# A vision tower kernel: the first group's preparation and the last group's finish rewritten, and another choice of the states that are summed apart

## Chip, cores and metric

The kernel runs on one core of a Trainium2 chip. The metric is the device time of one execution in microseconds (us), the median of three runs, and a ratio is the time of the changed kernel against the kernel before.

## What is computed

Eight sequences go through one layer of a tower. First the long convolution kernel of a diagonal state space model is worked out (heads 256, states 64, length 256) from x; the result k is the input of the rest. Then comes a Mamba block with its normalisations, then a mixture of eight experts with two experts per token and a capacity. The parts that matter here, cut from the reference:

```python
xz = x @ in_proj_w.T
x_inner, z = jnp.split(xz, 2, axis=-1)
xc = silu(causal_conv(x_inner, conv_w) + conv_b)          # 4 taps, per channel
x_dbl = xc @ x_proj_w.T                                    # dt (1), B (16), C (16)
dt = softplus(x_dbl[..., :1] @ dt_proj_w.T + dt_proj_b)
h  = exp(dt * A) * h + dt * B_t * xc                       # 16 states, a scan over 256 times
y  = sum_n h[n] * C_t[n] + D * xc
y  = y * silu(z)
o  = y @ out_proj_w.T + x
o  = layernorm(o) * ln_gamma + ln_beta
h1 = o + k;  xt = layernorm(h1);  logits = xt @ w_g;  top 2 of 8 experts
```

In between x of this block is the normalised k, and D is `skip_d` in the kernel.

## The kernel before

Three blocks follow one another, with a barrier of all engines between them: "states" (k, and the class token), "mamba" (eight groups, one per sequence) and "experts" (routing, then eight experts). The change is in "mamba" and in the first instructions of "experts".

In "mamba" every engine runs a program of its own, tied to the others by semaphores. A group g has 16 turns, one per state n. In turn n an engine does its `scan` part of group g, then a slice of `finish` for group g-1 and a slice of `project` for group g+1 (`steps`, lines 586 to 604). Group 0 is projected alone ahead of all turns, and group 7 is finished alone after all turns: these two stretches I call the front and the tail. Groups 1 to 6 run in a loop of three rounds with two groups each. Which slice belongs to which turn stands in the table `TURNS` (line 567).

The `scan` part, per turn: POOL multiplies dtx by B (`bx_of`, line 708, two instructions); PE transposes bx to channels (line 1042); ACT makes the decay factors (`da_of`, line 801, four instructions); DVE scans (`scan_of`, line 931, four instructions) and PE transposes the result back (line 1060) into bank 4 (first half of the times, c=0) and bank 5 (c=1). Then the products with C are summed into `yt`. For c=0 DVE does that (`add_of`, line 946). For c=1 the list `APART` (line 572) decides: for a state n in it, ACT copies bank 5 times C into `cy` (`cy_of`, line 820) and POOL adds it to `yp` (`yp_of`, line 716, two turns later than the scan, the first of the list excepted, which ACT writes straight into `yp`); for a state not in it, DVE does a second addition in turn n+1. State 0 is copied by ACT (line 810). `merge` adds `yp` to `yt`.

`project` for a group: statistics of k_in (line 912), rstd on POOL, xn (line 921), PE transposes, the in-projection in four units xin0, xin1, z0, z1 (line 1094), which ACT copies out of bank 6 (z through silu, line 857), the convolution `cv` with tap 0 on POOL (line 742, two instructions for each half of the channels) and taps 1 to 3 on DVE (line 973, six instructions for each half), its silu `xc` (line 854), x_dbl (line 1100), |v| and relu(v) (lines 871, 872), then softplus in steps: `uu` (ACT, 876), `ww` (POOL, 748), `lw` (ACT, 881) beside `absv` (DVE, 982) and `relv` (POOL, 752), `dt` (DVE, 986), `dtx` (POOL, 755), and its transpose (1122, copied at 886). ACT loads another function table around the silu operations (line 65).

`finish` for a group: merge (POOL, 761), transposes of yt (PE, 1137), yg (DVE, 996), the gate (POOL, 764), the out-projection (PE, 1145), o (DVE, 1002), statistics, rstd on POOL (696, 698), normalising o (921), two operations with ln_bc and one with k_res on POOL (771 to 773), statistics of h1, xt (921), its transpose, the logits (1160, 895). SP issues every load and store. In "experts" DVE begins with some constants and then the top values and indices of 17 tiles (lines 1340, 1343).

## Time and profile before

| | us |
|---|---|
| median of 3 runs | 1066.34 |
| lowest and highest | 1064.77, 1066.77 |
| the profiled execution | 1066.48 |
| its span, first to last instruction | 1064.7 |
| busy: PE, DVE, ACT, POOL | 766.9, 849.0, 506.1, 685.5 |
| mean granted TensorE clock, share of full | 0.888 |

The span is 1.8 us shorter than the profiled execution's own time; the rest lies around the instructions. Busy shares are averages over the three blocks, so a stretch is to be read by itself: the first scan begins at 156.58 us, and the last addition of the last group ends at 731.4 us.

### The profile page before, as it was taken

To read this page: it belongs to the slowest core of one execution; us is meant where nothing else is said; L and a number is where in the kernel's file an instruction comes from. 1 tells how busy PE (TensorE), PEld (TensorE's weight loads), DVE (VectorE), ACT (ScalarE), POOL (GpSimd) and SP (SyncE) were. 2 spreads that over 40 slices of the span, in tenths; PEclk is the share of its full clock that TensorE was granted. 3 is DMA by queue.
4 is the path that set the end of the run, shared out by engine and by line. 5 is a ranking of instruction groups with operands and counts; after the bars stand their busy time and mean duration, and the time that the engine had idled before them with its cause. 6 is when DMAs were issued, how large, how long until landed. Compare 5 with 4: busy or idle time off the path is not lost. (4 is left out here: it accounts for less than half of the span.)

```text
span 1064.7 us, 18935 instructions
## 1 busy us (share of the span) xinstructions
PE 766.9 (72%) x5998; PEld 687.3 (65%) x5998; DVE 849.0 (80%) x1456; ACT 506.1 (48%) x1140; POOL 685.5 (64%) x734
## 2 busy tenths in 40 slices
PE   0545537777687687687686787764238999999998
PEld 0545326666575575576576666653128999999998
DVE  7996229999999999999999999995496655665652
ACT  2101246766757657557566667651005433344431
POOL 4863145775975865947757758773327577777773
PEclk9995659899998998988998988987558999999999
DMA  4011100000001001001001000000204333424320
GB/s 139 3 39 42 41 0 30 0 2 23 29 1 51 3 0 49 1 10 40 3 10 40 1 30 10 2 21 0 98 23 127 111 100 123 137 86 134 100 66 29
DMA packets 36565, 46.62 MB, mean 44 GB/s; under 512 B 14119, under 2 KB 27325, under 8 KB 36227
## 3 DMA queue, kind: packets, MB, share of 16 engines
q1 hardware_dynamic: 29570, 33.07, 9.6%
q0 software_dynamic: 6912, 12.66, 3.9%
q8 instruction: 27, 0.44, 0.2%
q14 instruction: 56, 0.45, 0.1%
HBM read 33.57 MB, written 11.81 MB: 43 GB/s over the span
## 5 line engine op out<-in xcount | busy, mean ns | idle before, releaser
L931 DVE TENSOR_TENSOR_SCAN hs<-da,h,bank 128x256 f32<-128x256 f32 x512 | 339.4, 724 | 10.6 <-PE bank L1042 8.9
L1060 PE MATMUL bank<-ident,hs 128*128 128x128 f32 x1024 | 157.0, 300 | 104.4 <-DVE yt L946 104.0
L801 ACT ACTIVATE da<-dt,neg_a 128x256 f32<-128x256 f32 x512 | 215.3, 503 | 0.7 <-DVE hs L931 0.4
L1060 PEld LDWEIGHTS bank<-ident,hs 128*128 128x128 f32 x1024 | 126.3, 154 | 133.2 <-DVE hs L931 113.4
L708 POOL TENSOR_SCALAR bx<-dtxt,bc 128x512 f32<-128x512 f32 x256 | 185.2, 738 | 12.8 <-ACT dtxt L886 6.0
L1042 PE MATMUL bank<-ident,bx 128*128 128x128 f32 x1024 | 150.9, 297 | 3.3 <-POOL bx L708 3.2
L1611 PE MATMUL bank<-w2s,hts 128*112 128x256 f32 x1152 | 139.3, 281 | 0.0
L1042 PEld LDWEIGHTS bank<-ident,bx 128*128 128x128 f32 x1024 | 132.5, 156 | 6.1 <-POOL bx L708 3.4
L1611 PEld LDWEIGHTS bank<-w2s,hts 128*112 128x112 f32 x1152 | 135.3, 175 | 0.1
L716 POOL TENSOR_TENSOR yp<-yp,cy 128x512 f32<-128x512 f32 x80 | 102.2, 1278 | 31.1 <-ACT cy L820 30.9
L1596 PE MATMUL bank<-xes,w1s 128*128 128x306 f32 (+1 forms) x768 | 116.3, 312 | 4.4 <-DVE xes L1437 4.4
L1596 PEld LDWEIGHTS bank<-xes,w1s 128*128 128x128 f32 x768 | 115.0, 191 | 4.5 <-issue 4.5
L820 ACT ACTIVATE cy<-bank,bc 128x512 f32<-128x512 f32 x80 | 54.8, 685 | 118.1 <-PE bank L1060 118.1
L946 DVE SCALAR_TENSOR_TENSOR yt<-bank,bc,yt 128x512 f32<-128x512 f32 x152 | 107.9, 727 | 0.3 <-PE bank L1060 0.3
L1458 DVE TENSOR_TENSOR hts<-ht,hts 128x336 fp32r<-128x336 f32 (+1 forms) x128 | 77.2, 634 | 29.1 <-ACT ht L1309 28.3
L1308 ACT ACTIVATE hts<-bank 128x336 fp32r<-128x336 f32 (+1 forms) x128 | 56.3, 440 | 63.9 <-PE bank L1596 56.9
L1094 PE MATMUL bank<-xnt,win 128*128 128x256 f32 x256 | 72.1, 432 | 19.5 <-ACT zs L857 17.0
L1535 POOL DMA_INDIRECT out<-eo,idx x48 | 50.6, 1055 | 52.0 <-DVE eo L1469 45.5
L1469 DVE SCALAR_TENSOR_TENSOR eo<-bank,wslot,acc 112x256 f32<-112x256 f32 x48 | 22.7, 481 | 69.1 <-PE bank L1611 55.0
L1522 POOL DMA_INDIRECT xr<-xt_scr,idx x48 | 52.4, 1091 | 33.0 <-issue 30.8
L1094 PEld LDWEIGHTS bank<-xnt,win 128*128 128x128 f32 x256 | 52.6, 214 | 31.1 <-ACT zs L857 19.1
L973 DVE SCALAR_TENSOR_TENSOR cv<-xin,par,cv 128x256 f32<-128x256 f32 x96 | 62.4, 690 | 10.2 <-POOL cv L742 9.0
(230 smaller groups left out, 1157.8 us busy)
## 6 DMA issues: line engine op xcount, KB each, us to landing
w<-in_c_fc SPq DMA_DIRECT2D x8, 1024.0 KB, 5.3
w<-in_c_proj SPq DMA_DIRECT2D x8, 1024.0 KB, 5.9
...
```

The costliest lines, as they stand in the source:

```text
L708: g_.tensor_scalar(bx[:, n % 4, c, :], dtxt[:, s, c, :], bc[:, s, c, n + 1:n + 2], 1.0, ALU.mult, ALU.mult).then_inc(bx_ready, 1)
L716: g_.tensor_tensor(yp[:, s, :], yp[:, s, :], cy[:, i % 2, :], ALU.add).then_inc(yp_added, 1)
L801: ins = a(da[:, n % 4, k, :], dt[:, s, k, :], ACT.Exp, scale=neg_a[:, k, n:n + 1])
L931: ins = v.tensor_tensor_scan(hs[:, n % 2, k, :], da[:, n % 4, k, :], bank[2 * (n % 2) + k // 2][:, (k % 2) * GT:(k % 2 + 1) * GT], h0[:, k ...
L946: v.scalar_tensor_tensor(yt[:, s, c, :], bank[4 + c][:, :], scale, yt[:, s, c, :], ALU.mult, ALU.add)\
L973: ins = v.scalar_tensor_tensor(cv[:, k, :], xin[:, k, 1 + tap:1 + tap + GT], conv_w[:, k, tap:tap + 1], cv[:, k, :], ALU.mult, ALU.add)
L1042: last = nc.tensor.transpose(b[:, i * GT + c * P:i * GT + (c + 1) * P], bx[:, n % 4, c, k * P:(k + 1) * P], ident[:, :])
L1060: last = nc.tensor.transpose(bank[4 + c][:, k * P:(k + 1) * P], hs[:, n % 2, k, c * P:(c + 1) * P], ident[:, :])
L1094: last = mm(P_BANK[:, i * GT:(i + 1) * GT], win[:, j, cols], xnt[:, j, :], start=(j == 0), stop=(j == KL - 1))
L1458: v.tensor_tensor(hts[:, 1, f, HALVES[h]], ht[:, i % 4, 0:n], hts[:, 0, f, HALVES[h]], ALU.subtract)\
L1596: last = mm(bank[2 + i % 4][:, 0:n], w1s[:, w, j, f * P:(f + 1) * P], xes[:, x, j, HALVES[h]], start=(step == 0), stop=(step == len(produc ...
L1611: product = mm(bank[6 + m % 2][0:SLOT_P, 0:L], hts[:, x, f, m * SLOT_P:(m + 1) * SLOT_P], w2s[:, w, f, :], start=(step == 0), stop=(step = ...
```

## The change

1. `APART` is another list of eleven states. It no longer has 4, 8, 12 and 15, and has 2, 6, 10 and 14 instead. It holds for all eight groups.
2. Front: the second half of k_in (c=1) is loaded by ACT's queue instead of SP's. z0 and z1 are copied without silu, ahead of the second half of xc, and their silu is done in place in turn 1 of the first group, with two table loads of its own. uu, ww, lw, absv, relv, dt and dtx are done in two halves, relv and dtx on DVE instead of POOL.
3. Tail: merge and gate go from POOL to DVE, the gate in halves. The transposes of yt write to banks 0 and 1, c=0 ahead of the merge; the out-projection writes to banks 7 and 6 and takes the halves in turn. The normalisation of o, ln_bc and k_res become two operations on DVE per half: (o - mean) * gamma, then times rstd plus `cv`, where `cv` = beta + k_res is made early on POOL.
4. The top values and indices of 15 of the 17 tiles are found in the tail; "experts" keeps two. `top` and `topi` are allocated for the whole kernel.

The diff, cut to its core:

```diff
@@ mamba: tables @@
-APART = (1, 3, 4, 5, 7, 8, 9, 11, 12, 13, 15)
+APART = (1, 2, 3, 5, 6, 7, 9, 10, 11, 13, 14)
@@ sync: load @@
-        for c in range(CH):
+        for c in range(1 if at_front(g) else CH):
@@ gpsimd: project @@
+            if at_front(g):
+                pool.wait_ge(u_half, 1)
+                g_.tensor_scalar(ww[:, half(0), :], uu[:, half(0), :], 1.0, 1.0, ALU.add, ALU.mult).then_inc(one_u_half, 1)
+                pool.wait_ge(u_ready, 1)
+                g_.tensor_scalar(ww[:, half(1), :], uu[:, half(1), :], 1.0, 1.0, ALU.add, ALU.mult).then_inc(one_u_ready, 1)
+                return
...
-        if n == turn["rel"]:
...
-            g_.tensor_tensor(dtx[:, :, :], dt[:, s, :, :], xc[:, s, :, :], ALU.mult).then_inc(dtx_ready, 1)
+            if not at_front(g):
+                g_.tensor_tensor(dtx[:, :, :], dt[:, s, :, :], xc[:, s, :, :], ALU.mult).then_inc(dtx_ready, 1)
@@ gpsimd: finish @@
-        if n == turn["merge"]:
+        if n == turn["merge"] and at_end(g):
+            pool.wait_ge(copied_k, 16 * (g + 1))
+            pool.wait_ge(xc_ready, 2 * (g + 1))
+            g_.tensor_tensor(cv[:, 0:CH, :], ln_bc[:, 1:2, :].broadcast_to([P, CH, L]), k_res[:, s, :, :], ALU.add)\
+                .then_inc(kb_ready, 1)
...
-        if n == turn["gate"]:
+        if n == turn["gate"] and not at_end(g):
...
-        if n == turn["h1"]:
+        if n == turn["h1"] and not at_end(g):
@@ gpsimd: flush @@
+            yp_of(g, s, NS - 2)
@@ scalar: ahead of the turns @@
+    for b in range(NB):
+        src = k_scr.rearrange("(u hb) (q b c) (s a) -> u b c (hb q) s a", u=2, q=4, b=NB, s=8)
+        src = src[1, b, 0:1, :, :, :].rearrange("c r s a -> (c r) s a")
+        act.dma_start(k_in[:, 1, b * NA:(b + 1) * NA], src).then_inc(ld_k, 16)
@@ scalar: scan @@
+        if first and n == 1:
+            table_set(SET_SILU)
+            act.wait_ge(pu_took, NPU)
+            a(zs[:, 0, :, :], zs[:, 0, :, :], ACT.Silu)
+            table_set(SET_EXP_LN)
@@ scalar: project @@
+        if at_front(g) and n == FRONT_Z:
+            table_set(SET_SILU)
+            act.wait_ge(conv_ready, 1)
+            a(xc[:, s, half(0), :], cv[:, half(0), :], ACT.Silu).then_inc(xc_ready, 1)
+            for kk in range(2):
+                unit(f"z{kk}")
+                a(zs[:, s, half(kk), :], P_BANK[:, :].rearrange("p (k t) -> p k t", k=2), ACT.Copy).then_inc(pu_took, 1)
+            act.wait_ge(conv_ready, 2)
+            a(xc[:, s, half(1), :], cv[:, half(1), :], ACT.Silu).then_inc(xc_ready, 1)
+        if n == turn["silu"][0] and not at_front(g):
...
-            if n != turn["silu"][kk]:
+            if n != turn["silu"][kk] or at_front(g):
...
+            if at_front(g):
+                act.wait_ge(absv_ready, 2 * kk + 2)
+                a(uu[:, half(kk), :], absv[:, half(kk), :], ACT.Exp, scale=-1.0).then_inc((u_half, u_ready)[kk], 1)
+        if n == turn["u"] and not at_front(g):
...
+            if at_front(g):
+                act.wait_ge(one_u_half, 1)
+                a(lw[:, half(0), :], ww[:, half(0), :], ACT.Ln).then_inc(lnw_half, 1)
+                act.wait_ge(one_u_ready, 1)
+                a(lw[:, half(1), :], ww[:, half(1), :], ACT.Ln).then_inc(lnw_ready, 1)
@@ vector: project @@
+        if n == turn["fix"] and at_front(g):
+            for kk in range(2):
+                hk, last = half(kk), kk == 1
+                dve.wait_ge((one_u_half, one_u_ready)[kk], 1)
+                ins = v.scalar_tensor_tensor(absv[:, hk, :], ww[:, hk, :], -1.0, uu[:, hk, :], ALU.add, ALU.subtract)
+                ins.then_inc(dve_front, 1)
+                dve.wait_ge(dve_front, 4 * kk + 1)
+                v.tensor_tensor(relv[:, hk, :], relv[:, hk, :], absv[:, hk, :], ALU.subtract).then_inc(dve_front, 1)
+                dve.wait_ge((lnw_half, lnw_ready)[kk], 1)
+                dve.wait_ge(dve_front, 4 * kk + 2)
+                v.tensor_tensor(dt[:, s, hk, :], lw[:, hk, :], relv[:, hk, :], ALU.add).then_inc(dve_front, 1)
+                dve.wait_ge(dve_front, 4 * kk + 3)
+                v.tensor_tensor(dtx[:, hk, :], dt[:, s, hk, :], xc[:, s, hk, :], ALU.mult).then_inc(dve_front, 1)
+            dve.wait_ge(dve_front, 8)
+            dve.sem_inc(w_fix, 1)
+            dve.sem_inc(rel_fixed, 1)
+            dve.sem_inc(dt_ready, 1)
+            dve.sem_inc(dtx_ready, 1)
+            return
@@ vector: finish @@
+    def merge_end(g, s):
+        dve.wait_ge(y1_added, NY1 * (g + 1))
+        dve.wait_ge(yp_added, NYP * (g + 1))
+        v.tensor_tensor(yt[:, s, 1, :], yt[:, s, 1, :], yp[:, s, :], ALU.add).then_inc(merged, 1)
+    def gate_end(g, s):
+        for kk in range(2):
+            dve.wait_ge(tu_ready, NTU * g + kk + 1)
+            for i in range(2):
+                k = 2 * kk + i
+                ins = v.scalar_tensor_tensor(yg[:, k, :], xc[:, s, k, :], par[:, k, 7:8], END_BANKS[kk][:, i * GT:(i + 1) * GT],
+                                             ALU.mult, ALU.add)
+            ins.then_inc(tu_dve, 1)
+        for kk in range(2):
+            dve.wait_ge(tu_dve, NTD * g + kk + 1)
+            v.tensor_tensor(yg[:, half(kk), :], yg[:, half(kk), :], zs[:, s, half(kk), :], ALU.mult).then_inc(end_gate, 1)
+    def top_of(tiles):
+        dve.wait_ge(tu_act, NTA * (GROUPS - 1))
+        for j in tiles:
+            ins = v.max(top[:, j, :], logits[:, j, :])
+        ins.then_inc(end_top, 1)
+    def sum_end(g, s):
+        dve.wait_ge(copied_x, 16 * (g + 1))
+        dve.wait_ge(tu_ready, NTU * g + 3)
+        for c in range(CH):
+            ins = v.tensor_tensor(o[:, c, :], END_OUT[c][:, 0:L], x_res[:, s, c, :], ALU.add)
+        ins.then_inc(tu_dve, 1)
+        dve.wait_ge(tu_dve, NTD * (g + 1))
+        stats(1, o, dve_t, DVE_T_STEPS * g + 1, mvt_ready)
+        dve.wait_ge(mvt_ready, 2 * g + 1)
+        for c in range(CH):
+            v.scalar_tensor_tensor(o[:, c, :], o[:, c, :], mv[1][:, c, 0:1], ln_bc[:, 0, :], ALU.subtract, ALU.mult)\
+                .then_inc(end_step, 1)
+        dve.wait_ge(h1_stored, 16 * g)
+        dve.wait_ge(kb_ready, 1)
+        dve.wait_ge(rstdt_ready, 2 * g + 1)
+        for c in range(CH):
+            dve.wait_ge(end_step, c + 1)
+            ins = v.scalar_tensor_tensor(h1[:, c, :], o[:, c, :], rstd[1][:, c:c + 1], cv[:, c, :], ALU.mult, ALU.add)
+        ins.then_inc(h1_ready, 1)
+    def index_of(tiles):
+        dve.wait_ge(end_top, 1)
+        for j in tiles:
+            v.max_index(topi[:, j, :], top[:, j, :], logits[:, j, :])
...
     def finish(g, s, n):
+        if at_end(g):
+            early = [*range(2 * (GROUPS - 1)), 16]
+            if n == turn["yg"][0]:
+                merge_end(g, s)
+                gate_end(g, s)
+                top_of(early)
+            if n == turn["o"]:
+                sum_end(g, s)
+            if n == turn["stats3"]:
+                dve.wait_ge(h1_ready, g + 1)
+                stats(1, h1, dve_t, DVE_T_STEPS * g + 2, mvt_ready)
+            if n == turn["xt"]:
+                dve.wait_ge(rstdt_ready, 2 * g + 2)
+                dve.wait_ge(xt_stored, 16 * g)
+                for c in range(CH):
+                    norm(1, xt, h1, c).then_inc(xt_ready, 1)
+                index_of(early)
+            if n == NS - 1:
+                dve.sem_inc(turn_ends, 1)
+            return
@@ tensor: to_time, c == 1 @@
-                wait(pe, cy_ready, NAP * g)
+                wait(pe, y1_added, NY1 * g)
@@ tensor: finish @@
+    def ygt_end(g, s):
+        pe.wait_ge(y0_added, NS * (g + 1))
+        for c in range(CH):
+            if c == 1:
+                pe.wait_ge(merged, g + 1)
+            for kk in range(2):
+                for i in range(2):
+                    k = 2 * kk + i
+                    last = nc.tensor.transpose(END_BANKS[kk][:, i * GT + c * P:i * GT + (c + 1) * P],
+                                               yt[:, s, c, k * P:(k + 1) * P], ident[:, :])
+                if c == 1:
+                    last.then_inc(tu_ready, 1)
+    def out_end(g, s):
+        pe.wait_ge(pu_took, NPU * (g + 1))
+        wait(pe, tu_act, NTA * g)
+        for kk in range(2):
+            pe.wait_ge(end_gate, kk + 1)
+            for c in range(CH):
+                for k in (2 * kk, 2 * kk + 1):
+                    last = mm(END_OUT[c][:, 0:L], yg[:, k, c * P:(c + 1) * P], wout[:, k, :],
+                              start=(k == 0), stop=(k == KD - 1))
+        last.then_inc(tu_ready, 1)
     def finish(g, s, n):
+        if at_end(g):
+            if n == 1:
+                ygt_end(g, s)
+                out_end(g, s)
@@ experts, vector @@
-    for j in range(NT):
+    for j in (14, 15):
...
-    for j in range(NT):
+    for j in (14, 15):
```

How the list changes the order, at two places. POOL in the loop, from the gate of turn 3 on (bx is the product with B, cv tap 0, yp the sum apart; ISA and REGISTER_ALU rows carry waits and counts). Before:

```order
L764 TENSOR_TENSOR yg<-yg,zs 128x1024
L46 ISA
L739 ISA
L742 TENSOR_SCALAR cv<-xin,par 128x256 x2
L46 ISA
L708 TENSOR_SCALAR bx<-dtxt,bc 128x512 x2
L739 REGISTER_ALU
L742 TENSOR_SCALAR cv<-xin,par 128x256 x2
L46 ISA
L708 TENSOR_SCALAR bx<-dtxt,bc 128x512 x2
L714 ISA
L716 TENSOR_TENSOR yp<-yp,cy 128x512
```

And now:

```order
L793 TENSOR_TENSOR yg<-yg,zs 128x1024
L46 ISA
L755 ISA
L758 TENSOR_SCALAR cv<-xin,par 128x256 x2
L46 ISA
L724 TENSOR_SCALAR bx<-dtxt,bc 128x512 x2
L730 ISA
L732 TENSOR_TENSOR yp<-yp,cy 128x512
L755 REGISTER_ALU
L758 TENSOR_SCALAR cv<-xin,par 128x256 x2
L46 ISA
L724 TENSOR_SCALAR bx<-dtxt,bc 128x512 x2
```

An addition to yp, that of state 2, now stands between bx and the second pair of tap 0.

DVE at the front, from the convolution to the first scan. Before:

```order
L973 SCALAR_TENSOR_TENSOR cv<-xin,par,cv 128x256 x12
L982 SCALAR_TENSOR_TENSOR absv<-ww,uu 128x1024
L986 TENSOR_TENSOR dt<-lw,relv 128x1024
L931 SCALAR_TENSOR_TENSOR hs<-da,h,bank 128x256 x4
L912 BN_STATS st<-k_in 128x6 x2
```

And now:

```order
L1030 SCALAR_TENSOR_TENSOR cv<-xin,par,cv 128x256 x12
L1042 SCALAR_TENSOR_TENSOR absv<-ww,uu 128x512
L1045 TENSOR_TENSOR relv<-relv,absv 128x512
L1048 TENSOR_TENSOR dt<-lw,relv 128x512
L1050 TENSOR_TENSOR dtx<-dt,xc 128x512
L1042 SCALAR_TENSOR_TENSOR absv<-ww,uu 128x512
L1045 TENSOR_TENSOR relv<-relv,absv 128x512
L1048 TENSOR_TENSOR dt<-lw,relv 128x512
L1050 TENSOR_TENSOR dtx<-dt,xc 128x512
L988 SCALAR_TENSOR_TENSOR hs<-da,h,bank 128x256 x4
```

Two wide operations have become eight of half the width, and relv and dtx have come over from POOL.

## Rows read from the trace of the kernel before

**Rows 1.** Windows: stretch, length, busy us of PE, PEld, DVE, ACT, POOL; PEclk, DMA share, GB/s

```profile
105.90:156.60 50.70, 21.54 (x68) 14.12 (x69) 9.50 (x21) 16.52 (x32) 11.50 (x14) 0.60 0.08 22
156.60:729.00 572.40, 422.45 (x2722) 359.42 (x2720) 557.69 (x920) 363.14 (x783) 406.69 (x458) 0.91 0.05 17
729.00:763.40 34.40, 13.25 (x44) 9.96 (x44) 8.08 (x21) 1.47 (x3) 10.44 (x11) 0.57 0.04 15
```

**Rows 2.** Timeline, SP, first load: start, us, engine, line, tiles, count

```profile
106.03 5.16 SPq L630 DMA_DIRECT2D k_in<-k_scr  x8
```

**Rows 3.** Timeline, DVE, first group; in brackets idle time before it and what ended it

```profile
112.76 0.75 DVE L912 BATCH_NORM_STATS2 st<-k_in 128x6 f32<-128x256 f32 x2 [16.40 <-DMA k_in<-k_scr]
```

**Rows 4.** Windows, the stretch in which xn and k_in are copied

```profile
115.80:118.90 3.10, 2.41 (x8) 1.71 (x8) 0.05 (x1) 0.69 (x2) 0.00 (x0) 0.50 0.45 169
```

**Rows 5.** Timeline, ACT, first group's silu part

```profile
130.34 0.63 ACT L854 ACTIVATE xc<-cv 128x512 f32<-128x512 f32 x1 [1.40 <-DVE cv L973]
131.03 0.60 ACT L857 ACTIVATE zs<-bank 128x512 f32<-128x512 f32 x1
131.65 1.28 ACT L65 ACT_TABLE_LOAD   x1
```

**Rows 6.** Timeline, first group's dt and dtx

```profile
142.73 1.06 ACT L881 ACTIVATE lw<-ww 128x1024 f32<-128x1024 f32 x1 [1.16 <-POOL ww L748]
...
144.04 2.34 POOL L752 TENSOR_TENSOR relv<-relv,absv 128x1024 f32<-128x1024 f32 x1 [1.34 <-DVE absv L982]
146.49 1.23 DVE L986 TENSOR_TENSOR dt<-lw,relv 128x1024 f32<-128x1024 f32 x1 [2.53 <-POOL relv L752]
147.79 2.34 POOL L755 TENSOR_TENSOR dtx<-dt,xc 128x1024 f32<-128x1024 f32 x1 [1.42 <-DVE dt L986]
```

**Rows 7.** Timeline, ACT, turns 0 to 2 of the first group

```profile
160.43 1.27 ACT L810 ACTIVATE yt<-bank,bc 128x512 f32<-128x512 f32 x2 [1.85 <-PE bank L1060]
164.36 0.60 ACT L838 ACTIVATE xnt<-bank 128x512 f32<-128x512 f32 x1 [2.66 <-PE bank L1083]
```

**Rows 8.** Timeline, DVE, conv of the first group

```profile
127.59 2.71 DVE L973 SCALAR_TENSOR_TENSOR cv<-xin,par,cv 128x256 f32<-128x256 f32 x6 [1.75 <-POOL cv L742]
```

**Rows 9.** Timeline, DVE, conv in turns 3 and 4 of group 3

```profile
385.49 1.39 DVE L946 SCALAR_TENSOR_TENSOR yt<-bank,bc,yt 128x512 f32<-128x512 f32 x2
386.78 3.33 DVE L973 SCALAR_TENSOR_TENSOR cv<-xin,par,cv 128x256 f32<-128x256 f32 x6
...
393.25 4.96 DVE L973 SCALAR_TENSOR_TENSOR cv<-xin,par,cv 128x256 f32<-128x256 f32 x6
```

**Rows 10.** Timeline, POOL, the same turns

```profile
390.30 1.08 POOL L742 TENSOR_SCALAR cv<-xin,par 128x256 f32<-128x256 f32 x2 [2.28 <-ACT xin L847]
...
396.61 1.32 POOL L716 TENSOR_TENSOR yp<-yp,cy 128x512 f32<-128x512 f32 x1 [0.98 <-ACT cy L820]
```

**Rows 11.** Timeline, last group's tail, all engines

```profile
730.69 0.75 DVE L946 SCALAR_TENSOR_TENSOR yt<-bank,bc,yt 128x512 f32<-128x512 f32 x1 [0.27 <-PE bank L1060]
...
733.79 1.26 POOL L761 TENSOR_TENSOR yt<-yt,yp 128x512 f32<-128x512 f32 x1
...
739.36 2.34 POOL L764 TENSOR_TENSOR yg<-yg,zs 128x1024 f32<-128x1024 f32 x1 [4.31 <-DVE yg L996]
...
741.84 6.40 PE L1145 MATMUL bank<-wout,yg 128*128 128x256 f32 x16 [3.48 <-POOL yg L764]
...
749.91 0.25 DVE L917 BATCH_NORM_AGGREGATE mv<-st 128x2 f32<-128x6 f32 x2
...
751.36 0.73 DVE L921 TENSOR_SCALAR o<-o,mv,rstd 128x256 f32<-128x256 f32 x2 [1.21 <-POOL rstd L698]
...
756.15 0.75 DVE L912 BATCH_NORM_STATS2 st<-h 128x6 f32<-128x256 f32 x2 [4.05 <-POOL h L773]
```

**Rows 12.** Timeline, DVE, start of the routing

```profile
764.23 1.54 DVE L1340 MAX8 top<-logits 128x8 f32<-128x8 f32 x17
...
768.25 0.19 DVE L1345 TENSOR_TENSOR ee<-top 128x17 f32<-128x17 f32 x1
```

More of the change, by code:

```diff
@@ L609, in apart, with at_front, pu_index, at_end @@
                 eng.sem_inc(waits_apart, 1)
-            def pu_index(name):
-                return P_UNITS.index(name)
+            def at_front(g):
+                return isinstance(g, int) and g == 0
+            def pu_index(name, g=None):
+                return (FRONT_UNITS if at_front(g) else P_UNITS).index(name)
+            END_BANKS = (bank[0], bank[1])
+            END_OUT = (bank[7], bank[6])
+            def at_end(g):
+                return isinstance(g, int) and g == GROUPS - 1
+            def half(kk):
+                return slice(2 * kk, 2 * kk + 2)
             def tu_taken(name, who):
@@ L748, in project @@
                         g_.tensor_scalar(ww[:, :, :], uu[:, :, :], 1.0, 1.0, ALU.add, ALU.mult).then_inc(one_u_ready, 1)
-                    if n == turn["rel"]:
+                    if n == turn["rel"] and not at_front(g):
                         pool.wait_ge(w_fix, g + 1)
@@ L982, in project @@
                         v.scalar_tensor_tensor(absv[:, :, :], ww[:, :, :], -1.0, uu[:, :, :], ALU.add, ALU.subtract).then_inc(w_fix, 1)
-                    if n == turn["dt"]:
+                    if n == turn["dt"] and not at_front(g):
                         dve.wait_ge(lnw_ready, g + 1)
@@ L1139, in finish @@
                         last.then_inc(tu_ready, 1)
-                    if n == turn["out"]:
+                    if n == turn["out"] and not at_end(g):
                         pe.wait_ge(tu_dve, NTD * g + 2)
```

28 lines of the change are left out of this document (15 added, 13 removed).

## The prediction

> **What bounds the kernel now.** I read the busy times by stage first [rows 1]. From the first to the last scan DVE is busy for 557.69 of 572.40 us, and no other engine comes near (PE 422.45): the middle lasts as long as DVE's instructions. At the front (50.7 us) and in the tail (34.4 us) no engine is busy for even half the time, so there a chain of single operations sets the end. The change shortens these two chains, and in the middle it moves DVE's and POOL's work without making it less. Then I read the timeline of the front [rows 2 to 7], of turns 3 and 4 of a middle group [rows 8 to 10], and of the tail and what follows it [rows 11, 12]. The sum is made against the profiled execution, 1066.48 us, which stands 0.14 us above the median of the runs. About 0.2% (2.1 us) is what a measurement of this kernel can tell from no change.
>
> **Front, the load.** SP issues eight loads of k_in one behind the other, 5.16 us from 106.03 [rows 2]; the statistics begin at 112.76 [rows 3], 1.57 us behind the last issue. With four on each queue the last issue ends 2.58 us earlier. ACT is idle there. I take -2.4 us, as its first issue may be slower than SP's; the bounds are 0, if the data and not the issuing is the limit, and -2.6. Against the data as limit speaks that the copies a little later keep the DMA engines busy 0.45 of a stretch and move 169 GB/s in it [rows 4], while 256 KB in 6.7 us are 39. The Trainium skill (DMA: Bandwidth & Descriptors, Issuing engines are not separate DMA queues) says that a second issuing engine saves only the sequencer's time to initiate, which is usually small against the transfer. By "usually small" this term would be near 0. In the rows here issuing is 5.16 of the 6.73 us.
>
> **Front, the order of z and xc.** ACT waits 1.40 us for the convolution's second half, does xc in 0.63, then z1 at 131.03 [rows 5]. Now z1, which PE has finished only about then, comes first and xc behind it. x_dbl needs both, and between them PE has nothing to do. This costs one operation, +0.6 us (bounds 0, if z1 comes earlier, and +0.7).
>
> **Front, softplus.** ACT is free for Ln 1.16 us before it starts at 142.73 [rows 6]. From 142.73 to the end of dtx at 150.13 the chain is absv, relv (2.34 on POOL), dt (1.23), dtx (2.34). Now the first half's ww is made while PE and ACT still work on the second half of v, and so are its absv and relv. Ln of the first half can start at about 141.3 and takes some 0.6. Then come six operations on DVE in a row, of half width. A whole-width one takes 1.23; for a half I take 0.70 with its wait. That is 141.95 + 6 x 0.70 = 146.15, against 150.13: -3.9 us (bounds -3.0, at 0.85 each, and -4.5). Ln of the second half is hidden under the first two of them.
>
> **Front, the late silu.** The silu of z in turn 1 costs ACT two table loads of 1.28 [rows 5] and about 1.06, together 3.6 us. ACT has idle stretches of 1.85 and 2.66 us ahead of and behind the copies of state 0 [rows 7]. These copies, which PE's next transposes wait for, start 1.8 us later, at 162.2, and end at 163.5, ahead of 164.36, where ACT waited anyway. So 0 (bounds 0 and +1.7, rival D). Queued behind it on ACT are da of state 3 and the copy of xnt; both have the same cover.
>
> Front together: -2.4 + 0.6 - 3.9 = -5.7 us.
>
> **Tail.** (a) Merge. DVE adds state 15's first half at 730.69 and POOL's merge ends at 735.05 [rows 11], behind ACT's copy and POOL's addition. Now state 15 is not apart: DVE adds its second half too (385.49: two such take 1.39 [rows 9], so 0.70) and merges in 0.70; the end is near 732.75, -2.3 us. (b) From the merge to the end of the out-projection are 13.2 us now (735.05 to 748.24), of which POOL's gate is 2.34 and PE 6.40 [rows 11]. PE stays: 16 passes at half clock. Ahead of it remain the c=1 transposes of half the channels (0.65), four yg operations (1.75) and half a gate (0.70), with waits 3.2 instead of 6.8: -3.6 us. (c) From 748.24 to the statistics of h1 at 756.15 are 7.9 us: o and its statistics up to 750.16 (2.0 with two operations for one), then rstd with 1.20, then three POOL operations, for which DVE waits 4.05 us [rows 11]. Now the centring lies under the wait for rstd, and two operations (0.9) follow it: 2.0 + 1.2 + 0.9 = 4.1, -3.8 us. The early cv on POOL lies under DVE's additions. (d) The rest up to the logits stays. (e) Routing: from 764.23 to 768.25 [rows 12] DVE finds top values and indices of 17 tiles; 0.6 of it is the small operations ahead. Of the 3.4 left 15/17 go: -2.9 us (15 index pairs lie under the last transposes and logits, 15 top values under the out-projection; uncovered they would cost these 2.9 again). Tail together: -2.3 - 3.6 - 3.8 - 2.9 = -12.6 us (bounds -11 and -14, by PE's clock in (b), which was at 0.57 of full, 1.2 GHz for most of it [rows 1]).
>
> **Middle.** DVE has as many additions as before: in turns 3, 7, 11 and 15 one goes, in 5, 9, 13 and 0 one comes, 0.70 each. Three things don't cancel. In turn 3 the convolution also waits for tap 0, which POOL ends some 0.2 us before the second addition would have ended, so only 0.25 of the 0.70 is seen (+0.4). DVE's six operations with two inputs in SBUF take 2.71 us when POOL is idle [rows 8], 3.33 beside one pair of bx, and 4.96 in turn 4 [rows 9] beside yp of states 3 and 4, the last of which meets the last of them [rows 10]. State 2's yp now stands between bx and tap 0, in time beside turn 3's convolution: +1.0. State 4's yp is gone from turn 4: -1.0. State 6's yp now comes before turn 8's xt instead of beside it: -0.5 to +0.5. The Trainium skill (GPSIMD Engine Reference, Key points) says that GpSimd shares its SBUF interfaces with VectorE and contends with DVE instructions that have two SBUF inputs; by that alone the middle would be unchanged, since the count of yp is; the rows say that what counts is which operations meet. I take 0 for seven groups, with bounds of -5 and +5 (0.7 per group each way). POOL's order puts tap 0 and bx behind yp of state 2, where POOL was idle for 2.28 us [rows 10], which covers its 1.3.
>
> **Sum.** 1066.48 - 5.7 - 12.6 + 0 = 1048.2 us.
>
> **Rivals.**
> A, the middle gains: conv of turn 3 has mostly ended when yp of state 2 runs, and turn 4 keeps its -1.0. 7 x 0.7 = 5: 1043.2. For it: three of the six operations of turn 3 ran clear of POOL. Against: POOL is free at 388.0, in the middle of them.
> B, the middle loses: yp of state 2 costs its full 1.3, xt another 0.5 and the loop's way back to its start, which the second addition in turn 15 helped to hide, 0.6. Some 0.7 x 7: 1053.2.
> C, the second queue gives nothing, since the two share what limits the issue or the data: 1050.6. [rows 4] speak against it.
> D, the late silu holds up the first turns: were ACT held for twice 1.28 us by each load, the insertion is 6.2 us against 4.5 of idle time, +1.7, 1049.9. Against it: one load takes 1.28 [rows 5], and the rows hold no second span beside it; they do not show what ACT does right behind it. The Trainium skill (ScalarE: Activation LUTs, What ACT_TABLE_LOAD costs) counts a drain with each load, about 2.66 us for a switch, which would be this rival.
> E, slower: cy of state 2 comes a turn late. ACT makes it behind four da operations, POOL waits for it with tap 0 and bx queued behind, and the second convolution starts late by yp and tap 0, 1.32 + 1.08 = 2.4, with 1.0 in turn 3 on top: 3.4 x 7 = 23.8, so 1072.0. It decides from 2.6 us per group (18.3 / 7). Against it: ACT's instructions take 363 of the middle's 572 us and POOL was idle at just this place.
>
> **Numbers.** Forecast 0.52, A 0.18, B 0.15, C 0.09, D 0.03, E 0.03. The range takes in A to D and the bounds of the front and the tail, not E nor all bounds at once: 1042.0 to 1054.5. Faster by over 0.2%: 0.96; within 0.2%: 0.01; slower: 0.03.
>
> **What would show it.** The load: eight issues in two queues and the statistics near 110.3. The front: x_dbl behind the second xc, the last half of dtx ending near 144.4, and the first scan near 150.9, 5.7 earlier. Late silu: no wait of DVE in turns 1 and 2 of the first group. Middle: from first to last scan as long as before (570 us), turn 3 longer, turn 4 shorter, 3.3 us with one addition and 3.9 with two. Tail: from the last scan to the logits 9.7 us shorter, the top values of two tiles. I am wrong if the middle changes by more than 5 us, if DVE waits for PE or POOL in turns 3 to 5, or if the front's gain is under 3 us.

## The result, and the profile after

The changed kernel takes 1052.09 us (median, 1048.68 to 1054.27) against 1066.26 before: ratio 0.9867, 95% interval 0.9833 to 0.9900. Measured twice more it gave 1050.01 us (0.9836, 0.9814 to 0.9859) and 1051.47 us (0.9873, 0.9848 to 0.9899). It is faster by 14 to 18 us, and slower by 2 to 4 us than forecast (1048.2). The profiled execution is one of the longer ones, 1054.05 us with a span of 1052.2; it stands 2.0 us above the first median.

Stage by stage, in the two profiled executions (the marks are the first instruction of the first and the last scan, the first DVE instruction of the experts, the operations `ee` and `far` of the routing):

| stretch | before | after | change | forecast |
|---|---|---|---|---|
| start to first scan | 156.58 | 151.87 | -4.7 | -5.7 |
| first to last scan | 569.89 | 572.66 | +2.8 | 0 |
| last scan to the experts' first DVE instruction | 37.02 | 27.50 | -9.5 | -9.7 |
| from there to `ee` | 4.76 | 1.84 | -2.9 | -2.9 |
| `ee` to `far` | 19.53 | 18.52 | -1.0 | 0 |
| `far` to the end | 276.90 | 279.85 | +2.9 | 0 |

The windows of the changed kernel for the three stretches that answer to [rows 1] (columns as there):

```profile
105.90:151.87 45.97, 22.34 (x68) 14.68 (x69) 12.47 (x27) 16.63 (x34) 6.89 (x12) 0.85 0.09 24
151.87:724.50 572.63, 429.51 (x2714) 370.53 (x2712) 551.51 (x916) 367.75 (x787) 410.16 (x458) 0.88 0.05 17
724.50:752.00 27.50, 13.67 (x52) 10.46 (x52) 16.69 (x76) 1.47 (x3) 4.63 (x7) 0.70 0.05 19
```

DVE is busy for 551.51 us of the middle's 572.63, where it was for 557.69 of 572.40: it stands idle for 21.1 us instead of 14.7. (The middle of [rows 1] runs 2.5 us past the start of the last scan; cut there it is 555.2 of 569.9, idle for 14.7 as well.) The granted clock of the middle fell from 0.91 to 0.88. DVE is the tail's largest engine now, with 16.69 of 27.5 us.

The front, in the timeline of all engines (start, length, engine, line, operation, tiles; in brackets the idle time before it and what ended it):

```profile
110.27 0.75 DVE L969 BATCH_NORM_STATS2 st<-k_in 128x6 f32<-128x256 f32 x2 [14.15 <-DMA k_in<-k_scr]
...
123.83 3.78 PE L1244 MATMUL bank<-xnt,win 128*128 128x256 f32 x8 [0.69 <-ACT xin L886]
...
128.30 1.99 PE L1244 MATMUL bank<-xnt,win 128*128 128x256 f32 x8 [0.69 <-ACT zs L893]
...
131.59 1.89 PE L1250 MATMUL bank<-xc,wxp 128*33 128x256 f32 x8 [1.30 <-ACT xc L895]
...
136.73 1.13 PE L1258 MATMUL bank<-xdt,dtw 1*128 1x256 f32 x4 [1.66 <-ACT relv L920]
...
137.93 0.69 DVE L1042 SCALAR_TENSOR_TENSOR absv<-ww,uu 128x512 f32<-128x512 f32 x1 [10.11 <-POOL ww L764]
...
144.39 0.69 DVE L1050 TENSOR_TENSOR dtx<-dt,xc 128x512 f32<-128x512 f32 x1
...
145.57 1.09 PE L1272 MATMUL bank<-ident,dtx 128*128 128x128 f32 x4 [5.58 <-DVEq L1055]
...
151.87 2.66 DVE L988 TENSOR_TENSOR_SCAN hs<-da,h,bank 128x256 f32<-128x256 f32 x4 [6.79 <-PE bank L1192]
```

The statistics begin 2.5 us earlier than in [rows 3]. Then the unit z0 takes 3.78 us on PE, the next unit, z1, 1.99: the same 8 passes, first at 1.2 and then at 2.4 GHz. x_dbl starts at 131.59; in the kernel before the copy of z1, behind which it starts, ended at 131.63 [rows 5]. Nothing of the 2.5 us is left. From there DVE's eight halves run much as forecast, the last dtx starting at 144.39, and PE's transposes follow 0.49 us behind its end, released by DVE's queue of counts.

ACT, the late silu in turn 1 of the first group:

```profile
153.90 1.28 ACT L65 ACT_TABLE_LOAD   x1
155.19 1.06 ACT L864 ACTIVATE zs<-zs 128x1024 f32<-128x1024 f32 x1
156.26 1.28 ACT L65 ACT_TABLE_LOAD   x1
157.56 1.27 ACT L844 ACTIVATE yt<-bank,bc 128x512 f32<-128x512 f32 x2
```

Each load stands for 1.28 us, and the next operation starts 0.01 to 0.02 us behind its end. The first three turns of the first group take 3.62, 3.56 and 3.21 us, as before. The Trainium skill (ScalarE: Activation LUTs, What ACT_TABLE_LOAD costs) adds a drain of about 1.38 us to each switch; it doesn't show between these rows.

Group 3's convolution in turns 3 and 4, DVE and then POOL, which answer to [rows 9, 10]:

```profile
384.88 4.68 DVE L1030 SCALAR_TENSOR_TENSOR cv<-xin,par,cv 128x256 f32<-128x256 f32 x6 [0.34 <-POOL cv L758]
...
392.70 3.47 DVE L1030 SCALAR_TENSOR_TENSOR cv<-xin,par,cv 128x256 f32<-128x256 f32 x6
```

```profile
384.82 1.52 POOL L724 TENSOR_SCALAR bx<-dtxt,bc 128x512 f32<-128x512 f32 x2
386.31 1.44 POOL L732 TENSOR_TENSOR yp<-yp,cy 128x512 f32<-128x512 f32 x1
388.47 1.52 POOL L758 TENSOR_SCALAR cv<-xin,par 128x256 f32<-128x256 f32 x2 [0.72 <-ACT xin L886]
```

Turn 3's six operations now wait 0.34 for tap 0 and take 4.68 (3.33 before), beside bx and the yp of state 2 (1.44); turn 4's take 3.47 (4.96 before). In other groups turn 8 has a wait that was not there; all engines in group 2:

```profile
335.29 2.07 PE L1258 MATMUL bank<-xdt,dtw 1*128 1x256 f32 x4 [0.61 <-ACT relv L920]
...
337.28 1.97 PE L1210 MATMUL bank<-ident,hs 128*128 128x128 f32 x8
...
338.44 0.75 DVE L1003 SCALAR_TENSOR_TENSOR yt<-bank,bc,yt 128x512 f32<-128x512 f32 x1 [0.64 <-PE bank L1210]
```

PE runs at half clock here (eight transposes in 1.97; at full clock in group 3 they take 1.10), and DVE waits 0.64 us for them.

The tail, answering to [rows 11]:

```profile
728.65 1.60 DVE L1003 SCALAR_TENSOR_TENSOR yt<-bank,bc,yt 128x512 f32<-128x512 f32 x2 [0.84 <-PE bank L1210]
...
730.29 0.69 DVE L1069 TENSOR_TENSOR yt<-yt,yp 128x512 f32<-128x512 f32 x1
...
734.17 5.91 PE L1297 MATMUL bank<-wout,yg 128*128 128x256 f32 x16 [2.02 <-DVE yg L1082]
...
740.19 0.76 DVE L1096 TENSOR_TENSOR o<-bank,x_res 128x256 f32<-128x256 f32 x2 [4.53 <-PE bank L1297]
...
743.80 0.88 DVE L1109 SCALAR_TENSOR_TENSOR h<-o,rstd,cv 128x256 f32<-128x256 f32 x2 [0.76 <-POOL rstd L714]
...
744.72 0.75 DVE L969 BATCH_NORM_STATS2 st<-h 128x6 f32<-128x256 f32 x2
```

The merge ends at 730.98, 6.45 us behind the start of the last scan (8.58 before). From there to `o` are 9.2 us (13.2 before), from `o` to the statistics of h1 4.5 (7.9 before), and from these to the experts 7.3 (7.3).

The start of the routing, answering to [rows 12]:

```profile
752.78 0.62 DVE L1518 MAX8 top<-logits 128x8 f32<-128x8 f32 x2
...
753.86 0.19 DVE L1523 TENSOR_TENSOR ee<-top 128x17 f32<-128x17 f32 x1
...
754.18 0.44 DVE L1525 TENSOR_TENSOR oh<-iota,ef 128x272 f32<-128x272 f32 x1
...
754.66 0.30 DVE L1527 CAST ohb<-oh 128x272 bf16<-128x272 f32 x1
...
757.05 2.17 POOL L1676 TENSOR_SCALAR w1s<-w 128x1024 fp32r<-128x1024 f32 x2 [2.34 <-DMA w<-in_c_fc]
```

The top values of two tiles take 0.62 us. `oh` takes 0.44 us and `ohb` 0.30. Before they took 1.17 and 1.02, with POOL scaling `w1s` for 2.23 us beside them; now that POOL operation starts at 757.05, behind both.

### The profile page after: what moved, and what is told of

Its sections match the earlier page's. It is cut to its first block and busy times, and to the rows that moved or that the text cites. A ratio compares the mean times of both kernels' runs of the same rounds, so it can differ in the third digit from the quotient of the medians.

```text
span 1052.2 us, 18953 instructions
## 1 busy us (share of the span) xinstructions
PE 777.7 (74%) x5998; PEld 701.2 (67%) x5998; DVE 850.4 (81%) x1468; ACT 511.1 (49%) x1145; POOL 678.9 (65%) x729
## 5 line engine op out<-in xcount | busy, mean ns | idle before, releaser
L1210 PE MATMUL bank<-ident,hs 128*128 128x128 f32 x1024 | 165.2, 310 | 111.8 <-DVE yt L1003 108.6
L1210 PEld LDWEIGHTS bank<-ident,hs 128*128 128x128 f32 x1024 | 132.6, 159 | 141.5 <-DVE hs L988 117.4
L1192 PE MATMUL bank<-ident,bx 128*128 128x128 f32 x1024 | 158.3, 307 | 3.9 <-POOL bx L724 3.9
L1192 PEld LDWEIGHTS bank<-ident,bx 128*128 128x128 f32 x1024 | 139.9, 162 | 6.5 <-issue 3.8
L1244 PE MATMUL bank<-xnt,win 128*128 128x256 f32 x256 | 66.8, 407 | 3.1 <-ACT xin L886 1.8
L1707 POOL DMA_INDIRECT acc<-out,idx x48 | 58.5, 1219 | 13.5 <-issue 13.5
```

Source lines behind the costliest of these rows:

```text
L1192: last = nc.tensor.transpose(b[:, i * GT + c * P:i * GT + (c + 1) * P], bx[:, n % 4, c, k * P:(k + 1) * P], ident[:, :])
L1210: last = nc.tensor.transpose(bank[4 + c][:, k * P:(k + 1) * P], hs[:, n % 2, k, c * P:(c + 1) * P], ident[:, :])
L1244: last = mm(P_BANK[:, i * GT:(i + 1) * GT], win[:, j, cols], xnt[:, j, :], start=(j == 0), stop=(j == KL - 1))
```

## The experiments

Twelve runs, four at a time; the ratio is to the kernel before on the same chip. As executions of one kernel lie up to 11 us apart (17 of the kernel before: 1060.62 to 1070.39; six of list_2_14: 1040.99 to 1052.08), each profile is read by stretches, and stretches that share code are put together over kernels.

**The list of before in the changed kernel** (old_list; `to_time` waits on `cy_ready` again).

```diff
-APART = (1, 2, 3, 5, 6, 7, 9, 10, 11, 13, 14)
+APART = (1, 3, 4, 5, 7, 8, 9, 11, 12, 13, 15)
```

> The changed kernel with the list APART of before (its front, tail and routing stay). State 15 is apart again, so ACT's copy and POOL's yp stand ahead of the merge once more. Theory: the 2.8 us that the changed kernel lost between first and last scan come from the list (yp of state 2 beside turn 3's convolution, and tap 0 behind it). Then first to last scan is 569.9 again, turn 3 is 7.1 and turn 4 is 8.1 us with no wait for tap 0, and the tail is some 2 us longer: about 1051 to 1053 in all, the same as the changed kernel within 1 us. Rival: the loss comes from TensorE's granted clock, which was low for 134 us of this stretch instead of 103, whatever the list: then first to last scan stays at 572.7.

Measured: 1049.25 us, ratio 0.9839 (0.9821 to 0.9857). Its profiled execution is the fastest of its six, with 562.8 us from first to last scan, 7 less than the kernel before with the same list. The turns are as the theory had them: 7.30 and 7.60 us for turns 3 and 4, and no wait for tap 0. The rival falls, as the stretch did not stay at 572.7. The whole was nearly 2 us below the theory's 1051 to 1053, and one profile can't carry the size of the loss; where the 7 us lie is told with the table of turns. The tail is 30.5 us for 27.5:

```profile
719.01 1.26 POOL L732 TENSOR_TENSOR yp<-yp,cy 128x512 f32<-128x512 f32 x1 [5.77 <-ACT cy L854]
720.23 1.26 POOL L785 TENSOR_TENSOR cv<-ln_bc,k_res 128x512 f32<-128x512 f32 x1
720.37 1.66 DVE L1069 TENSOR_TENSOR yt<-yt,yp 128x512 f32<-128x512 f32 x1 [2.42 <-POOL yp L732]
```

The merge waits for POOL's yp of state 15 and then takes 1.66 us beside POOL's cv, where it takes 0.69 in the changed kernel.

**The list of before, 15 replaced by 14** (list_14).

```diff
-APART = (1, 2, 3, 5, 6, 7, 9, 10, 11, 13, 14)
+APART = (1, 3, 4, 5, 7, 8, 9, 11, 12, 13, 14)
```

> The changed kernel with the list of before in which only 15 is replaced by 14: (1,3,4,5,7,8,9,11,12,13,14). Theory (the list alone makes the middle's loss, at states 2 to 10): first to last scan about 570 to 571, the tail as in the changed kernel (27.5 us from last scan to the first DVE instruction of the experts), so 2 us faster than the changed kernel, about 1050. Rival (four states apart in a row, 11 to 14, make POOL or ACT late, or the clock makes the loss): DVE waits in turns 14 to 1 and the time is that of the changed kernel or more.

Measured: 1047.69 us, ratio 0.9805 (0.9779 to 0.9830); 569.5 us from first to last scan, tail 27.5. The theory holds for the stretches and the rival falls; by the median it is 4.4 us faster than the changed kernel, where 2 were expected.

**The changed front alone** (front_only: `at_end` is never true, old list, all 17 tiles in the experts).

> The kernel before with the changes of the front alone (second queue, z order, halves on DVE, late silu), old list, old tail, all 17 tiles in the experts. Theory: first scan 4.7 us earlier (151.9), first to last scan 569.9, the rest as before: 1061.6, minus 4.7. Rival: the front's gain is partly given back in turns 1 and 2 of the first group by the late silu (rival D of the prediction): first group's turns 1 and 2 longer by 1 us or more.

Measured: 1061.34 us, ratio 0.9947 (0.9929 to 0.9965), so 5.7 us, give or take 2. The first scan is at 150.17, 6.4 earlier; turns 0 to 2 of the first group are as before. The rival falls.

**The second queue alone** (two_queues).

```diff
-                    for c in range(CH):
+                    for c in range(1 if (isinstance(g, int) and g == 0) else CH):
```

and ACT issues the four loads of c=1, as in the change.

> The kernel before with one edit: the four loads of k_in's second half are issued by ACT's queue. Theory: the statistics begin 2.5 us earlier (110.3), but TensorE's clock rises at its own time (before at 126.1 us), so the unit z0 that ran at full clock in 1.99 us now starts near 123.8 and takes 3.78 at half clock; 1.8 of the 2.5 us are given back and the first scan comes only 0.5 to 1.0 us earlier: 1065.7. Rival: the clock rises with the work, 2.5 us earlier too; the first scan comes 2.5 us earlier: 1064.0.

Measured: 1065.56 us, ratio 0.9987 (0.9972 to 1.0003). The statistics begin at 110.31 as both said, and neither holds for what follows: in this execution three of the four units ran at full clock, and the first scan came at 152.71, 3.9 earlier. The gain of the kernel, 1.4 us, can't be told from 0.7 or from 2.5. Inconclusive.

**The changed kernel once more** (after_again).

> The changed kernel unaltered, once more. The same code between first and last scan took 562.8 to 572.4 us in the profiles of the kernels before, front_only, two_queues and old_list, so one profile says little of the list. Theory (the list costs 2 to 3 us, the rest of the scatter is TensorE's clock): ratio to before 0.9865, median about 1052, so 3 us above old_list and 5 above list_14. Rival (the list costs nothing, the first measurement fell on slow executions): ratio 0.984 or less, within 1 us of old_list.

Measured: 0.9836 with 1050.01 us, which was the rival's ratio, and 0.9873 in the third measurement below: the three straddle both. What decides is the table of turns further on. PE's z0 and the second half of dtv in this profile:

```profile
124.01 1.99 PE L1244 MATMUL bank<-xnt,win 128*128 128x256 f32 x8 [0.69 <-ACT xin L886]
...
135.12 1.13 PE L1258 MATMUL bank<-xdt,dtw 1*128 1x256 f32 x4 [1.66 <-ACT relv L920]
```

z0 takes 1.99 here, 3.78 in the profile above; the front's code is the same.

**The changed tail and list without the front** (tail_only: `at_front` is never true, one load queue, no late silu).

> The changed kernel with the front of before: one load queue, silu of z in the front, whole-width softplus with relv and dtx on POOL. New list, new tail, routing with two tiles. Theory: front parts and tail parts add up, the front being worth 5 to 6 us: some 5.5 us slower than the changed kernel, about 1057.5, ratio 0.991. Rival: they do not add up (what the front gives is taken back before the last scan): within 2 us of the changed kernel.

Measured: 1056.66 us, ratio 0.9888 (0.9857 to 0.9919); first scan at 156.65, as in the kernel before. Against the changed kernel beside it (0.9836) that is 0.0052 of 1067.6, or 5.6 us, give or take 4. By that alone the rival would be hard to exclude. The stretches do it: from first to last scan 572.9 us and the tail 27.5, as in the changed kernel (572.6 over its profiles, 27.5), so nothing of the front's gain is taken back there. The front's part adds up.

**All top values in the experts** (late_top).

```diff
-                            top_of(early)
...
-                            index_of(early)
...
-                for j in (14, 15):
+                for j in range(NT):
```

> The changed kernel with the top values and indices of all 17 tiles in the experts, none in the tail. Theory: the first DVE instruction of the experts to ee takes 4.8 instead of 1.8 us, and the one-hot operations oh and ohb again stand beside POOL's scaling of w1 (1.17 and 1.02 us instead of 0.44 and 0.30), so the stretch from ee to far is 1.0 longer too: 3.9 us slower than the changed kernel. Rival: oh and ohb stay at 0.44 and 0.30, and only 2.9 are lost; or nothing is, if the load of w1 is what is waited for behind the routing.

Measured: 1055.75 us, ratio 0.9877 (0.9855 to 0.9900), 4.4 us (0.0041, give or take 3 us) over the changed kernel beside it. The stretch to `ee` is 4.77, that from `ee` to `far` 19.63 for 18.53:

```profile
757.05 0.19 DVE L1521 TENSOR_TENSOR ee<-top 128x17 f32<-128x17 f32 x1
...
757.30 2.24 POOL L1674 TENSOR_SCALAR w1s<-w 128x1024 fp32r<-128x1024 f32 x2 [2.33 <-DMA w<-in_c_fc]
757.37 1.26 DVE L1523 TENSOR_TENSOR oh<-iota,ef 128x272 f32<-128x272 f32 x1
...
758.67 1.02 DVE L1525 CAST ohb<-oh 128x272 bf16<-128x272 f32 x1
```

`oh` and `ohb` are long again, beside POOL's `w1s`. The theory holds; the rivals fall.

**z behind x_dbl** (z_late: z0 behind bc, z1 in turn 0, its silu in turn 1 from the bank).

```diff
-FRONT_UNITS = "xnt xin0 xin1 z0 z1 xd dtv0 dtv1 bc dtxt0 dtxt1".split()
+FRONT_UNITS = "xnt xin0 xin1 xd dtv0 dtv1 bc z0 dtxt0 dtxt1 z1".split()
```

> The changed kernel with z taken out of the way of x_dbl in the front: TensorE does x_dbl, dtv0, dtv1 and bc right behind xin1, z0 behind bc, and z1 in turn 0 of the first group; ACT takes z1 through silu straight from the bank in turn 1. Theory (a unit of z costs what it takes and the clock rises in any case): x_dbl starts near 128.7 instead of 131.6, the first scan comes 2 to 3 us earlier. Rival (the rise of TensorE's clock depends on its work: without z behind xin1 it does not rise, and x_dbl, dtv and the transposes run at 1.2 GHz): dtv1 takes 2.07 again, x_dbl about 3.5, and the first scan comes at the same time or up to 1 us later.

Measured: 1052.62 us, ratio 0.9853 (0.9830 to 0.9875). PE, from x_dbl on:

```profile
128.47 3.59 PE L1258 MATMUL bank<-xc,wxp 128*33 128x256 f32 x8 [5.49 <-ACT xc L893]
132.52 2.07 PE L1266 MATMUL bank<-xdt,dtw 1*128 1x256 f32 x4 [0.47 <-ACT xdt L911]
...
140.78 3.60 PE L1252 MATMUL bank<-xnt,win 128*128 128x256 f32 x8 [0.32 <-ACT bc L931]
```

The rival's outcome holds. x_dbl starts at 128.47, but behind 5.49 us in which PE does nothing, it takes 3.59 us for 1.89 and both halves of dtv 2.07 for 1.13. The first scan, at 151.81, is no earlier than in the changed kernel (150.26 to 152.13). Its reason is only half right: the record of the granted clock has full speed from 123.6 to 127.0 us, while PE stood idle, and half from 127.0 on. So the clock did rise without z, about where it rose in after_again (123.3); it fell again before x_dbl, where in after_again it stayed up until 137.0. That is one profile; the medians (0.9853 for 0.9836) show no gain either.

**The changed kernel, list_14 again, and state 2 alone** on one chip (after_third, list_14_again, list_2_14). The last has

```diff
-APART = (1, 3, 4, 5, 7, 8, 9, 11, 12, 13, 14)
+APART = (1, 2, 3, 5, 7, 8, 9, 11, 12, 13, 14)
```

> The changed kernel unaltered, as the measure for the three kernels run beside it on the same chip. Theory: 0.984 to 0.986 of before, about 1051; first to last scan 570 to 574.

> The changed kernel with the list of before in which only 15 is replaced by 14, once more, beside the changed kernel. Theory (the list of the change costs turn 3, turn 8 and the last group some 4 us, and what the tail needs is only that 15 is not apart): 2 to 4 us faster than the changed kernel. Rival (what the profiles of the one list and of the other show is scatter of the clock): the same within 1 us.

> The changed kernel with the list (1,2,3,5,7,8,9,11,12,13,14): that of list_14 with state 2 in the place of 4, so the one swap that puts a yp between bx and tap 0 in turn 3. Theory (contention and the wait for tap 0 in turn 3 come from yp of state 2, turn 8's wait for TensorE from the later states): turn 3 is 8.1 us again, turn 4 6.5, turn 5 7.6, turns 8 and 9 as in list_14 (no 0.64 us wait of more groups than there); 2 us slower than list_14 over six groups. Rival: turn 3 stays near 7.2, and the loss of the changed kernel comes from states 6 and 10.

Measured: 1051.47 us (0.9873), 1046.89 us (0.9827, 0.9799 to 0.9855) and 1049.61 us (0.9838, 0.9805 to 0.9872). Over three and two measurements the changed kernel's ratio is 0.9859 and list_14's 0.9816: 4.6 us. The mean turns of groups 1 to 6, in us, from the starts of the scans: the list of before in 4 profiles (before, old_list, front_only, two_queues), that of the change in 6 (after, after_again, after_third, tail_only, late_top, z_late), list_14 in 3 (the two here and list14_front2 below), and list_2_14 in 1:

| turn | list before | changed | list_14 | list_2_14 |
|---|---|---|---|---|
| 0 | 4.35 | 5.01 | 5.00 | 5.00 |
| 3 | 7.25 | 8.13 | 7.28 | 8.21 |
| 4 | 7.70 | 6.54 | 7.67 | 6.51 |
| 5 | 6.95 | 7.61 | 6.95 | 7.60 |
| 7 | 5.00 | 4.34 | 5.00 | 5.00 |
| 8 | 4.92 | 5.09 | 4.55 | 4.25 |
| 9 | 4.34 | 5.00 | 4.34 | 4.34 |
| 11 | 3.87 | 3.21 | 3.87 | 3.87 |
| 13 | 3.21 | 3.87 | 3.21 | 3.21 |
| 15 | 4.26 | 3.64 | 3.79 | 3.59 |
| other six | 22.40 | 22.35 | 22.38 | 22.35 |
| first to last scan, whole | 568.5 | 572.6 | 567.0 | 566.1 |

Turn 3 of the changed list never took less than 8.03 us and that of the list before never more than 7.33. Turn 8 of this table is a mean of unlike things. With the list before and list_14 it takes 4.25 or 5.32 us, nothing between: `xt` takes 1.11 us and POOL's bx beside it gives way (0.89 for 0.69), or `xt` takes 2.18 and bx does not. Turn 8 of group 3 in the kernel before, and the same instruction in old_list:

```profile
416.52 2.18 DVE L921 TENSOR_SCALAR xt<-h,mv,rstd 128x256 f32<-128x256 f32 x2
```

```profile
409.39 1.11 DVE L978 TENSOR_SCALAR xt<-h,mv,rstd 128x256 f32<-128x256 f32 x2
```

Of the six turns 8 in groups 1 to 6, the long form stands in 5 of the kernel before, 0 of old_list, 4 of front_only, 6 of two_queues; 5 of list_14, 0 of list_14_again and of list14_front2. Between the kernel before and old_list that is 5.4 of the 7.1 us. With the changed list `xt` takes 1.41 to 1.54 in these groups, and turn 8 is 4.7 us or, where DVE waits for TensorE, 5.3. What decides between the forms of the unchanged code isn't shown.

Swapping 2 for 4 alone gives +0.93 in turn 3, -1.16 in turn 4 and +0.65 in turn 5: +0.42 a group, so the swap's rows are as the theory had them. Turn 8 is 4.25 in all six groups of list_2_14, without a wait for TensorE, so by this one profile the changed kernel's waits there come with the other states, 6 and 10 in place of 8 and 12. Its whole price isn't settled: by the medians 2.7 us, by the one profile nothing, with the intervals of the two ratios overlapping.

**Two more edits in the front of list_14** (list14_front2: the second half of xc ahead of the copy of z1; `dtx_ready` is the first of the four counts).

> list_14 with two more edits in the front: the second half of xc again ahead of the copy of z1 on ACT, and DVE raises dtx_ready first of its four counts, not last. Theory: the first costs nothing to z and saves the 0.6 us of one ACT operation between z1 and x_dbl, the second 0.3 us between the last dtx and TensorE's transposes: 0.9 us faster than list_14 (x_dbl 1.3 us behind z1's last pass becomes 0.7). Rival: x_dbl waits for the second half of xc in any case, as the convolution ends after z1: no gain from the first.

Measured: 1045.72 us, ratio 0.9820 (0.9792 to 0.9847), the fastest by its median, though not to be told from list_14. Rows of ACT, PE and DVE:

```profile
126.54 0.63 ACT L894 ACTIVATE xc<-cv 128x512 f32<-128x512 f32 x1 [1.90 <-DVE cv L1031]
127.07 0.58 ACT L896 ACTIVATE zs<-bank 128x512 f32<-128x512 f32 x1
...
127.71 1.92 PE L1251 MATMUL bank<-xc,wxp 128*33 128x256 f32 x8 [1.02 <-ACT zs L896]
...
141.48 0.69 DVE L1051 TENSOR_TENSOR dtx<-dt,xc 128x512 f32<-128x512 f32 x1
...
142.37 1.09 PE L1273 MATMUL bank<-ident,dtx 128*128 128x128 f32 x4 [5.29 <-DVEq L1053]
```

x_dbl starts 1.03 us behind z1's last pass (1.30 in list_14_again), as xc, begun at 126.54, holds the copy of z1 up by 0.35: 0.3 us saved of 0.6. PE's transposes start 0.20 us behind the last dtx instead of 0.49: 0.3, as expected.

## Why the prediction held, and where it was off

**The load, -2.4.** -2.5 in the pair of profiles, and the statistics begin at 110.1 to 110.6 in every kernel with two queues. Rival C falls at its own step. The Trainium skill (DMA: Bandwidth & Descriptors, Issuing engines are not separate DMA queues) calls the time saved usually small against the transfer. Here the measurement decides otherwise: it was 2.5 of 6.7 us.

**The order of z and xc, +0.6, and softplus, -3.9.** Right, once profiles with the same clock are compared. In after_again, where z0 and z1 ran as fast as in the kernel before, the way from the statistics to x_dbl is 19.54 us for 18.92 (+0.6), and that from x_dbl to the transposes of dtx 13.98 for 18.60. Of these -4.6, 0.94 is the second half of dtv at full clock (1.13 for 2.07), and +0.34 the counts that DVE's queue raises ahead of the transposes (0.49 for 0.15), which the prediction left out: -4.0 for the halves. The first scan came 6.3 us earlier there, in the profile first shown 4.7. The experiments give 5.7 (give or take 2) and 5.6 us (give or take 4) for the whole front, the forecast 5.7; that they meet so closely is luck. What the prediction lacked was that the clock is a term of the front by itself: a unit costs 1.99 or 3.78 us, and of the in-projection's four units one to three ran at half clock: the kernels with the changed front and no further edit of it start their first scan at 152.1 with three units at half clock (3 profiles), at 150.3 with two (3) and at 149.3 with one (3).

**The late silu, 0.** Right; rival D falls.

**The middle, 0.** This is the step that failed, and by the prediction's own terms. It had +0.4 and +1.0 in turn 3 and -1.0 in turn 4, which is +0.4 a group, and then "I take 0 for seven groups" instead of their sum, 2.8. Measured over ten profiles: turn 3 +0.88, which is +1.54 where the addition that went is taken out, and turn 4 -1.16, so +0.38 of the two: the sizes were right. The step also failed by the prediction's own sign, a wait of DVE for POOL in turns 3 to 5: DVE waits 0.3 to 0.5 us for tap 0 in turn 3 of each of the groups 1 to 6. Turn 8 was put down as -0.5 to +0.5 for xt meeting a yp. It came out at +0.17, but that is against a mean of two forms: +0.84 against the short one, -0.23 against the long. Turn 7 had lost its second addition, and where PE was at half clock DVE waited 0.64 for its transposes in turn 8. In all it is +0.53 a group, 3.2 us for the six groups; the first group adds nothing (its turns 3 and 4 are +0.7 and -1.3) and the last 0.9. So the changed list costs 572.6 - 568.5 = 4.1 us between the scans, within the bounds of 5 and near rival B, whose sum was 1053.2, though the loop's way back didn't come and xt lost only against its short form. The medians say nearly the same: the changed kernel's 0.9859 against old_list's 0.9839 is 2.1 us, in spite of a tail that is 3.0 us shorter, so 5.1. Rival A falls.

TensorE's clock goes with the loss, and the prediction had no term for it. The changed list has it at half for 127 to 143 us of the middle in all six profiles, the other lists for 99 to 112 in all eight. DVE's waits for TensorE between the scans are 4.0 us on average with the changed list and 1.7 with the list of before, those for tap 0 are 2.4 and none. As list_2_14 has 112 us at half clock, the lower clock comes with the other states of the list. Whether it is a cause of the loss or follows from it, no run separates.

Against the loss stand 3.0 us in the tail (30.5 to 27.5), as state 15 is no longer apart. Only that part of the list was needed: list_14 has the 3.0 and doesn't pay the 4.1. Rival E falls, by its size: DVE waits for tap 0 in turn 3 by 0.3 to 0.5 us, not by 2.4.

**The tail, -9.7, and the routing, -2.9.** -9.5 and -2.9 in the pair: the merge -2.1 for -2.3, the way to the end of the out-projection -4.1 for -3.6, from there to the statistics of h1 -3.3 for -3.8. The tail of before was 37.0 us in its profile and 35.6 in front_only and two_queues, that of the changed kernel 27.5, 27.5 and 27.1, so the gain is 8.1 to 9.9. Unforeseen came -1.0 behind `ee`, which hides a part of the middle's miss by luck: `oh` and `ohb` no longer meet POOL's `w1s` (-1.45), and a later operation meets it instead (`rank`, 0.89 for 0.49). The Trainium skill (GPSIMD Engine Reference, Key points) has GpSimd contend with DVE instructions that have two SBUF inputs; `oh` agrees, at 1.17 and 1.26 beside POOL and 0.44 alone.

**The experts' +2.9** is not of the change. The first two w1s of DVE and w2s of POOL, in the changed kernel, the kernel before, and front_only, whose experts are those of before (its second w1s, 1.21 us, is a row of its own):

```profile
782.41 4.54 DVE L1621 TENSOR_TENSOR w1s<-w,w1s 128x1024 fp32r<-128x1024 f32 x2
782.67 2.07 POOL L1676 TENSOR_SCALAR w2s<-w 128x1024 fp32r<-128x1024 f32 x2
```

```profile
797.35 3.20 DVE L1443 TENSOR_TENSOR w1s<-w,w1s 128x1024 fp32r<-128x1024 f32 x2
798.06 3.38 POOL L1498 TENSOR_SCALAR w2s<-w 128x1024 fp32r<-128x1024 f32 x2
```

```profile
789.14 3.41 DVE L1621 TENSOR_TENSOR w1s<-w,w1s 128x1024 fp32r<-128x1024 f32 x1
789.40 2.07 POOL L1676 TENSOR_SCALAR w2s<-w 128x1024 fp32r<-128x1024 f32 x2
```

DVE's two operations take 3.20 us in three of the profiles and 4.55 in eleven, with PE's first pass 1.8 us later behind `far` where they take 4.55. The unchanged experts of front_only and two_queues show the long form, the changed ones of old_list the short. From `far` to the end it is 276.9 to 277.5 us in the three profiles and 279.1 to 280.7 in the eleven, whichever the kernel. Where DVE starts 0.7 us ahead of POOL it is the short one, where 0.3 ahead the long one; that the lead decides is argued from these rows, and no run tested it. The profile of before had caught the short form, so the pair shows a loss of some 2.5 us that is not of the change.

So the forecast was 1048.2 us for 1050 to 1052. The middle's 2.8 us, worked out and not added, are the largest part of the difference; the other errors are smaller and partly cancel.
